# Key and value projections of two cross attentions: float32 products against three float32r products of high and low parts

### What is the reference?

```python
# B = 16, x: (16, 100, 256), ctx_768: (16, 361, 192), float32
def _L0_xattn_ref(latent_q, input_kv, W_Q, W_K, W_V, W_O, ...):   # 8 heads
    lat = layer_norm(latent_q, ln_lat_g, ln_lat_b)
    inp = layer_norm(input_kv, ln_in_g, ln_in_b)
    Q = (lat @ W_Q).reshape(B, Lq, H, dqk)
    K = (inp @ W_K).reshape(B, Lkv, H, dqk)
    V = (inp @ W_V).reshape(B, Lkv, H, dv)
    attn = softmax(einsum('bqhd,bkhd->bhqk', Q, K) * scale)
    out = einsum('bhqk,bkhd->bqhd', attn, V).reshape(B, Lq, V_CH)
    return out @ W_O

def _L1_xattn_ref(x, context, context_mask, Wq, Wk, Wv, Wo):      # 16 heads, masked
    q, k, v = x @ Wq, context @ Wk, context @ Wv                  # then by heads
    scores = where(context_mask, einsum('bhid,bhjd->bhij', q, k) * scale, max_neg)
    out = einsum('bhij,bhjd->bhid', softmax(scores), v)
    return out @ Wo
```

### What was edited?

The transposed context and the weights `wk`, `wv` are each split into a high part (the value rounded to float32r) and a low part (the rest). Each float32 product becomes three float32r products: high weights by high context, low weights by high context, high weights by low context. The key products take 362 columns instead of 361 (the last one is zero). The weights are split once per stage: ACT makes the high part, DVE the low one. The contexts are split once per batch element: ACT writes the high part, POOL subtracts it for the low one. In stage 1 ACT and DVE also still write the float32 `cT`, with ACT now reading the second chunk as well, and the `turn` step stands one batch element further ahead and in another slot. In stage 4 a new step `split` makes the parts three batch elements ahead.

```diff
+THREE = [(0, 0), (1, 0), (0, 1)]
...
 STEPS1 = {
-    (0, 0): [("turn", 0)], (0, 1): [("key", 0), ("stats", 0)], (0, 2): [("key", 1), ("keymid", 0)], (0, 3): [("keymid", 1), ("val", 0)],
-    (1, 0): [("val", 1), ("out", 0)], (1, 1): [("out", 1), ("zstats", 0)], (1, 2): [("val", 2), ("out", 2), ("normctx", 0)], (1, 3): [("norm", 0), ("znorm", 0)],
+    (0, 0): [("stats", 0)], (0, 1): [("key", 0)], (0, 2): [("key", 1), ("keymid", 0)], (0, 3): [("keymid", 1), ("val", 0), ("normctx", 0)],
+    (1, 0): [("val", 1), ("out", 0)], (1, 1): [("out", 1), ("zstats", 0)], (1, 2): [("val", 2), ("out", 2)], (1, 3): [("turn", 0), ("norm", 0), ("znorm", 0)],
...
 def cross: / PE
                 def key(b, i):
                     if i == 0:
-                        for c in range(2):
-                            wait_done(pe, ("turn", b, c))
+                        pe.wait_ge(c_low, b + 1)
+                        if b == 0:
+                            pe.wait_ge(w_low, 1)
                     p, signal = claim_side(("key", b, i))
-                    for k in range(2):
-                        last = mm(p[:, 0:S], w["wk1"][:, k, i * 128:(i + 1) * 128], cT[:, b % 2, k, :], start=(k == 0), stop=(k == 1))
+                    for m, (wp, cp) in enumerate(THREE):
+                        for k in range(2):
+                            last = mm(p[:, 0:SP1], wk_parts[wp][:, k, i * 128:(i + 1) * 128], cT_parts[cp][:, b % 2, k, :], start=(m == 0 and k == 0), stop=(m == 2 and k == 1))
                     last.then_inc(signal, 1)
 
                 def val(b, i):
                     p, signal = claim_side(("val", b, i))
                     j0, J = JT[i]
-                    for k in range(2):
-                        last = mm(p[0:J, 0:D], cT[:, b % 2, k, j0:j0 + J], w["wv1"][:, k, :], start=(k == 0), stop=(k == 1))
+                    for m, (wp, cp) in enumerate(THREE):
+                        for k in range(2):
+                            last = mm(p[0:J, 0:D], cT_parts[cp][:, b % 2, k, j0:j0 + J], wv_parts[wp][:, k, :], start=(m == 0 and k == 0), stop=(m == 2 and k == 1))
                     last.then_inc(signal, 1)
...
 ACT
                         if name == "turn":
+                            what = ("turn", b, 1)
+                            wait_full(act, what)
+                            fn(cT_parts[0][:, b % 2, 1, 0:S], bank_of(what)[0:CK, 0:S], ACT.Identity, bias=in_gb[:, 3:4], scale=in_gb[:, 1:2]).then_inc(c_high, 1)
                             what = ("turn", b, 0)
-                            wait_full(act, what)
+                            fn(cT_parts[0][:, b % 2, 0, 0:S], bank_of(what)[0:CK, 0:S], ACT.Identity, bias=in_gb[:, 2:3], scale=in_gb[:, 0:1])
                             fn(cT[:, b % 2, 0, :], bank_of(what)[0:CK, 0:S], ACT.Identity, bias=in_gb[:, 2:3], scale=in_gb[:, 0:1]).then_inc(done_of(what), 1)
...
+                fn(w_parts[0][:], w_both, ACT.Copy).then_inc(w_high, 1)
...
 POOL
+                        if name == "turn":
+                            for c in range(2):
+                                wait_done(pool, ("turn", b, c))
+                            nc.gpsimd.tensor_tensor(cT_parts[1][:, b % 2, :, 0:S], cT[:, b % 2], cT_parts[0][:, b % 2, :, 0:S].bitcast(F32), ALU.subtract).then_inc(c_low, 1)
...
 DVE
+                dve.wait_ge(w_high, 1)
+                for part in cT_parts:
+                    v.memset(part[:, :, :, S:SP1].bitcast(F32), 0.0)
+                v.tensor_tensor(w_parts[1][:], w_both, w_parts[0][:].bitcast(F32), ALU.subtract).then_inc(w_low, 1)
...
 masked_cross: the same for key, val and the weights, and
+    (3, 0): [("norm", 0)], (3, 1): [("querymid", 0), ("split", 0)],
...
+                        if name == "split":
+                            act.wait_ge(cT_in[b % 3], 16 * (b // 3 + 1))
+                            if b >= 2:
+                                wait_full(act, ("val", b - 2, 2))
+                            fn(cT_parts[0][:, b % 2, :, 0:S], cT[:, b % 3], ACT.Copy).then_inc(c_high, 1)
...
+                        if name == "split":
+                            pool.wait_ge(c_high, b + 1)
+                            nc.gpsimd.tensor_tensor(cT_parts[1][:, b % 2, :, 0:S], cT[:, b % 3], cT_parts[0][:, b % 2, :, 0:S].bitcast(F32), ALU.subtract).then_inc(c_low, 1)
```

More of the change, by code:

```diff
@@ L567, in beside1 @@
     for name, i in STEPS1[hg, slot]:
-        ahead = {"turn": KLEAD1, "key": KLEAD1, "keymid": KLEAD1, "val": KLEAD1, "stats": KLEAD1 + 1, "normctx": KLEAD1 + 1, "zstats": ZLEAD, "znorm": ZLEAD, "out": -1, "norm": -1}[name]
+        ahead = {"turn": KLEAD1 + 1, "key": KLEAD1, "keymid": KLEAD1, "val": KLEAD1, "stats": KLEAD1 + 1, "normctx": KLEAD1 + 1, "zstats": ZLEAD, "znorm": ZLEAD, "out": -1, "norm": -1}[name]
         if 0 <= b + ahead < B:
@@ L601, in cross @@
         cx, cT = sb("cx", [128, 2, 3, DC]), sb("cT", [CK, 2, 2, S])
+        cT_parts = [sb("cT_hi", [CK, 2, 2, SP1], F32R), sb("cT_lo", [CK, 2, 2, SP1], F32R)]
+        w_parts = [sb("w_hi", [CK, 4 * D], F32R), sb("w_lo", [CK, 4 * D], F32R)]
+        wk_parts, wv_parts = ([p[:, at:at + 2 * D].rearrange("p (c n) -> p c n", c=2) for p in w_parts] for at in (0, 2 * D))
+        w_both = packed[0:CK, C * D:C * D + 4 * D]
         kpieces, krest = sb("kpieces", [128, 2, C, 3, SP1], BF16), sb("krest", [128, C, S])
@@ L626, in cross @@
         stack_in = [sem(f"stack_in{i}") for i in range(KSLOTS1)]
+        c_high, c_low, w_high, w_low = sem("c_high"), sem("c_low"), sem("w_high"), sem("w_low")
         kp_out, qp_out = [sem("kp_out0"), sem("kp_out1")], sem("qp_out")
@@ L806, in _ @@
                     val(2, i)
+                turn(3)
                 for h in range(8):
@@ L926, in _ @@
                 do([("turn", 1, 0), ("key", 1, 0), ("key", 1, 1), ("keymid", 1, 0), ("keymid", 1, 1), ("val", 1, 0), ("val", 1, 1), ("val", 1, 2)])
-                do([("turn", 2, 0), ("key", 2, 0), ("key", 2, 1), ("keymid", 2, 0), ("keymid", 2, 1), ("val", 2, 0), ("val", 2, 1), ("val", 2, 2)])
+                do([("turn", 2, 0), ("key", 2, 0), ("key", 2, 1), ("keymid", 2, 0), ("keymid", 2, 1), ("val", 2, 0), ("val", 2, 1), ("val", 2, 2), ("turn", 3, 0)])
                 for u in range(2 * B):
@@ L966, in do @@
                     for name, b, i in steps:
-                        if name == "keymid":
+                        if name == "turn":
+                            for c in range(2):
+                                wait_done(pool, ("turn", b, c))
+                            nc.gpsimd.tensor_tensor(cT_parts[1][:, b % 2, :, 0:S], cT[:, b % 2], cT_parts[0][:, b % 2, :, 0:S].bitcast(F32), ALU.subtract).then_inc(c_low, 1)
+                        elif name == "keymid":
                             pool.wait_ge(k_mid, 2 * b + i + 1)
@@ L981, in _ @@
                 pool.wait_ge(const_in, 32)
-                do([("stats", 0, 0), ("zstats", 0, 0), ("zstats", 1, 0), ("zstats", 2, 0), ("zstats", 3, 0), ("keymid", 0, 0), ("keymid", 0, 1)])
-                do([("stats", 1, 0), ("querymid", 0, 0), ("stats", 2, 0), ("zstats", 4, 0), ("zstats", 5, 0), ("zstats", 6, 0), ("keymid", 1, 0), ("keymid", 1, 1)])
-                do([("stats", 3, 0), ("zstats", 7, 0), ("keymid", 2, 0), ("keymid", 2, 1)])
+                do([("stats", 0, 0), ("zstats", 0, 0), ("zstats", 1, 0), ("zstats", 2, 0), ("turn", 0, 0), ("zstats", 3, 0), ("keymid", 0, 0), ("keymid", 0, 1)])
+                do([("stats", 1, 0), ("querymid", 0, 0), ("turn", 1, 0), ("stats", 2, 0), ("keymid", 1, 0), ("keymid", 1, 1), ("zstats", 4, 0), ("zstats", 5, 0), ("turn", 2, 0), ("zstats", 6, 0)])
+                do([("keymid", 2, 0), ("keymid", 2, 1), ("stats", 3, 0), ("zstats", 7, 0), ("turn", 3, 0)])
                 for hg in range(2):
@@ L1063, in do @@
                             what = ("turn", b, 1)
-                            wait_full(dve, what)
+                            dve.wait_ge(c_high, b + 1)
                             v.tensor_scalar(cT[:, b % 2, 1, :], bank_of(what)[0:CK, 0:S], in_gb[:, 1:2], in_gb[:, 3:4], ALU.mult, ALU.add).then_inc(done_of(what), 1)
@@ L1099, in _ @@
                 dve.wait_ge(w_in, 16)
-                do([("turn", 0, 0), ("znorm", 2, 0), ("znorm", 3, 0), ("key", 0, 0), ("key", 0, 1), ("stats", 1, 0), ("turnx", 0, 0), ("query", 0, 0), ("query", 0, 1)])
-                do([("normctx", 1, 0), ("turn", 1, 0), ("key", 1, 0), ("key", 1, 1), ("stats", 2, 0), ("zstats", 4, 0), ("normctx", 2, 0), ("zstats", 5, 0), ("znorm", 4, 0), ("zstats", 6, 0), ("znorm", 5, 0), ("znorm", 6, 0)])
-                do([("stats", 3, 0), ("zstats", 7, 0), ("normctx", 3, 0), ("turn", 2, 0), ("key", 2, 0), ("key", 2, 1), ("znorm", 7, 0)])
+                dve.wait_ge(w_high, 1)
+                for part in cT_parts:
+                    v.memset(part[:, :, :, S:SP1].bitcast(F32), 0.0)
+                v.tensor_tensor(w_parts[1][:], w_both, w_parts[0][:].bitcast(F32), ALU.subtract).then_inc(w_low, 1)
```

(43 more changed lines are left out.)

### Where does the old version spend its time?

How to read it: one execution, slowest core, us unless ns; L and a number is a source line. 1 busy time by engine, 2 the same in 40 slices (tenths; PEclk the granted TensorE clock), 3 DMA queues, 4 the chain that set the end, 5 groups by cost and what they waited for, 6 DMA issues and landing times. The chain is left out here.

```text
span 1543.7 us, 28500 instructions
## 1 busy us (share of the span) xinstructions
PE 1279.7 (83%) x11025; PEld 885.6 (57%) x11025; DVE 805.9 (52%) x1824; ACT 553.0 (36%) x1071; POOL 536.2 (35%) x702
## 2 busy tenths in 40 slices
PE   6999994797989896963899856999999958778893
PEld 4766762465656574532566633666666648566672
DVE  3576684565545463551455553656666626423336
ACT  3343431343324333531333323555555523222222
POOL 4343453342323222131555521333233211344435
PEclk8587565899879797766898977999999977889996
DMA  5422101553333421004332126534444231211114
GB/s 168 127 82 74 49 1 63 169 159 113 111 107 110 124 83 40 0 4 135 97 93 69 34 87 158 147 112 138 120 130 121 67 124 60 84 56 55 48 32 128
DMA packets 93462, 141.97 MB, mean 92 GB/s; under 512 B 11207, under 2 KB 73870, under 8 KB 92818
## 3 DMA queue, kind: packets, MB, share of 16 engines
q1 hardware_dynamic: 85474, 127.76, 28.5%
q0 software_dynamic: 3072, 7.48, 1.5%
q10 hardware_dynamic: 4784, 4.91, 1.1%
HBM read 100.83 MB, written 40.01 MB: 91 GB/s over the span
## 5 line engine op out<-in xcount | busy, mean ns | idle before, releaser
L2212 DVE TENSOR_REDUCE c_shift<-c_pa 100x1 f32<-100x361 f32 x256 | 133.6, 529 | 73.4 <-PE c_pa L1937 70.8
L2143 ACT ACTIVATE c_pT<-c_pb,c_colbias 128x400 f32<-128x400 f32 (+1 forms) x192 | 113.8, 593 | 93.6 <-PE c_pb L1949 93.2
L2164 POOL TENSOR_TENSOR c_dshift<-c_ident,c_shift 100x400 bf16<-100x400 f32 x64 | 54.5, 852 | 124.6 <-DVE c_shift L2212 124.6
L1009 DVE TENSOR_REDUCE c_shift<-c_pa 100x1 f32<-100x361 f32 x128 | 66.6, 526 | 55.3 <-PE c_pa L718 54.9
L1937 PE MATMUL c_pa<-c_kstack,c_qstack 97*100 97x361 bf16 x256 | 85.3, 339 | 11.8 <-DMA c_qstack<-c_qp 11.7
L387 POOL TENSOR_TENSOR s_dshift<-s_ident,s_shift 100x400 bf16<-100x400 f32 x64 | 55.1, 861 | 106.4 <-DVE s_shift L481 106.4
L936 ACT ACTIVATE c_pT<-c_pb 128x400 f32<-128x400 f32 (+1 forms) x96 | 48.3, 503 | 93.7 <-PE c_pb L731 93.4
L1659 POOL TENSOR_TENSOR s_dshift<-s_ident,s_shift 100x400 bf16<-100x400 f32 x64 | 54.5, 854 | 73.9 <-DVE s_shift L1715 73.4
L1963 PE MATMUL c_po<-c_pT,c_vx 128*32 128x100 f32 (+1 forms) x1536 | 72.3, 261 | 0.0
L1949 PEld LDWEIGHTS c_pb<-c_qstack,c_kstack 96*128 96x128 bf16 (+1 forms) x768 | 59.8, 109 | 17.4 <-issue 1.5
L1642 ACT ACTIVATE s_pT<-s_pb 100x400 f32<-100x400 f32 x64 | 32.2, 503 | 104.2 <-PE s_pb L1513 104.1
(11 more groups left out here) (345 smaller groups left out, 3371.6 us busy)
## 6 DMA issues: line engine op xcount, KB each, us to landing
c_kstack<-c_kp SPq DMA_DIRECT2D x192, 181.0 KB, 3.3
c_kp<-c_kpieces SPq DMA_DIRECT2D x32, 543.0 KB, 4.3
s_qstack<-s_qp SPq DMA_DIRECT2D x48, 200.0 KB, 3.9
s_kstack<-s_kp SPq DMA_DIRECT2D x48, 200.0 KB, 3.8
c_qstack<-c_qp SPq DMA_DIRECT2D x48, 200.0 KB, 3.7
s_qp<-s_qpieces SPq DMA_DIRECT2D x8, 600.0 KB, 3.4
s_kp<-s_kpieces SPq DMA_DIRECT2D x8, 600.0 KB, 5.0
c_qp<-c_qpieces SPq DMA_DIRECT2D x8, 600.0 KB, 4.9
```

The lines of the kernel that those rows point to most:

```text
L1009: v.tensor_reduce(shift[:, b % 2, h:h + 1], bank_of(("head", b, h))[0:T, 0:S], AX, ALU.max).then_inc(done["pa"], 1)
L2143: fn(pT[0:J, u % 3, j, :], bank_of(what)[0:J, 0:GT], ACT.Exp, bias=colbias[0:J, j, b:b + 1], scale=0.25).then_inc(done["pb"], 1)
L2212: v.tensor_reduce(shift[:, b % 2, h:h + 1], bank_of(("head", b, h))[0:T, 0:S], AX, ALU.max).then_inc(done["pa"], 1)
```

### How long did it take before?

| what | value |
|---|---|
| time, median of 3 (lowest to highest) | 1551.59 us (1529.31 to 1555.51) |
| profiled execution: its time, its span | 1545.51 us, 1543.7 us |
| mean granted clock of TensorE | 0.847 |
| busy of the span: PE, DVE, ACT, POOL | 1279.7, 805.9, 553.0, 536.2 us |
| key products of stage 1 (L685), 128 records of 361 columns | 56.1 us busy |
| value products of stage 1 (L692), 128 and 64 records of 256 columns | 36.2 and 16.5 us busy |
| key products of stage 4 (L1905), 128 records | 47.6 us busy |
| value products of stage 4 (L1912), 128 and 64 records | 32.8 and 16.4 us busy |
| POOL product of 100x400 in stage 4 (L2164), mean of one | 852 ns |
| ACT exponential of 128x400 in stage 4 (L2143), mean of one | 593 ns |
| DVE maximum of 100x361 in stage 4 (L2212), mean of one | 529 ns |
| longest single waits of PE at L718, stage 1 between 380 and 580 us | 2 waits, 13.4 us, the longest 7.0 us |

### What was expected?

TensorE was taken to bound both cross attentions, the second almost wholly; 1551.6 us, less 29 saved (15 in stage 4, 14 in stage 1), plus 7 for the starts, gave 1530 us, range 1508 to 1549.

### What happened to the run time?

Change in run time: +4.2%.

The changed kernel takes 1601.35 us (median of 4 runs, 1596.77 to 1615.15), beside 1543.95 us for the kernel before (median of 4). It is slower: ratio 1.042, 95% interval 1.0292 to 1.0547. That is 1603.65 over 1539.07 us, the means with one slow run of the kernel before, 1555.51 us, left out; the two medians alone give 1.037. The profiled execution took 1605.17 us, with a span of 1603.4 us.

A forecast was written before the change was run, and what follows sets the result against it.

The forecast's parts named there:

- That TensorE bounds the second cross attention: Second cross attention (stage 4): TensorE busy 98.22 of 100 us at clock 1.00, so time saved comes off nearly in full.
- The saving per element: Keys and values of both cross attentions: six float32r records replace four, saving 0.96 us per batch element at full clock.
- That the first cross attention gives nearly as much: Stage 1: 14 us saved over 16 elements, at lower clock with about a fifth hidden in waits; stage 4 saves 15.
- In the steady part ACT and POOL have room for some 2 us more per element: Both cross attentions' steady part: ACT busy 53.83 and POOL 30.15 of 100 us, so the added work fits.
- a late POOL as the way to 1585 us: Both stages: low parts delay POOL's diagonals, TensorE waits about 2 us per element, ending near 1585 us; slower chance 0.05.
- The granted clock: Both cross attentions: clock 0.86 in one and 1.00 in the other blurs the result by some 10 us either way.
- What the longer starts cost: Start of both stages: first keys wait for weight and context splits, two chains in stage 4, three in stage 1; roughly 7 us.

### Why was the prediction wrong?

The main cause of the slowdown: the low part of each context is made by a chain over ACT and POOL that ends just after TensorE wants it for the keys. TensorE stood idle for 1.58 us at six elements in the loop of the first cross attention and for 0.81 to 2.54 us at 13 elements in that of the second, and after the longer ones of these waits (four of the six, and all three of 2.54 us) its granted clock fell to 0.50, the 1.2 GHz level, for some 9 to 14 us. With nothing changed but the slot in which the parts are made, one step earlier in the first cross attention and two in the second, the ratio to the kernel before went from 1.042 (1601.35 us) to 1.0065 (1551.78 us); with the float32 products of the kernel before behind the same waits it was 1.0568 (1624.96 us). The failed step of the prediction is the one that put the work on ScalarE (ACT) and GpSimd (POOL) at nothing because both had room.

Point by point:

- That TensorE bounds the second cross attention, and that its time comes off the span there: right. With the parts made earlier, and so without the waits, 260 us of that loop had TensorE busy for 255.77 us at a clock of 1.00, and an element took 18.05 us in place of 18.93.
- The saving per element, forecast at 0.96 us from the float32r products of the experts stage: nearly right, 0.88 us measured in the second cross attention. A key output fell from 1.46 to 1.25 us between its neighbours, by 0.21 us where 0.24 were forecast. That the first cross attention gives nearly as much is not shown: with the parts made earlier its loop was 281.6 us in one profile and, with the same loop, 292.2 us in another, beside 292.3 us before. The Trainium skill's page "FP8 and Floating Point Precision", section "TensorE Precision Notes", says that true float32 takes 4 passes through the array. By that rule three products replace four passes, and the trace agrees on the direction: the key output's time fell by 14%, less than the quarter of its passes.
- "In the steady part ACT and POOL have room for some 2 us more per element": this is the step that failed. The room was there, POOL was busy for 36.02 of 100 us of the second cross attention afterwards, but room says nothing of when the result comes. It was put at nothing without following that chain to the key that reads it. In the second cross attention ACT's copy (0.79 us) and POOL's subtraction (1.58 us) came one after the other, ending after the time of the key, and at every fourth element POOL first had 1.70 us of query pieces to do. In the first, three writes on ACT (about 0.65 us each) and 1.58 us on POOL stood between the transposes and the key two slots on. The prediction named a late POOL as the way to 1585 us, but by its diagonals and not by the part that the keys read, and gave it 5%.
- The granted clock was held for noise of 10 us either way. It was as large a part of the loss as the waits, and in the first cross attention the larger part. Of the second cross attention's loop, 320.7 us long, 15.7 us were waits for the low part, and 5% of it, 16 us, was the clock's fall from 1.00 to 0.95, against 14 us that the products saved. In the first, TensorE's idle time in the loop rose from 31.2 to 35.5 us only, while the loop grew by 19.5 us, from 292.3 us at a clock of 0.90 to 311.8 us at 0.81. Some of the clock is indeed noise: with the parts made earlier it was 0.92 in one profile and 0.88 in another with the same loop. The Trainium skill's page "TensorE: Matmul & The Clock Gate", section "HAM oscillation — how this bites in real kernels", describes a loop in which a wait throttles the engine and the next block starts cold, every time round; the traces here agree for the waits of 2.54 us, each followed by a clock of 0.50 for over 9 us, but not for every wait: none of the ten of 0.8 us was followed by a fall.
- What the longer starts cost was put at 7 us and measured at 16.3 us in the changed kernel: 6.5 us in the first cross attention and 9.8 us from the end of the stage before the second to its loop. The estimate added up the durations on ACT and POOL. It left out that VectorE (DVE), which now splits the weights first, waits for them ahead of its other steps of the second cross attention: its fill of one row of the query stack, 10.72 us long, began 15.8 us behind the end of the stage before, in place of 6.7, and TensorE's transposes waited 9.36 us in place of 4.40. With the first elements back in float32 and the weights split after them, the two starts and the gap ahead of the second were 20.9 us shorter in the profile than with the parts made earlier alone, and the ratio went from 1.0065 to 0.9924. The clock of the first start varied as well (0.73 in the changed kernel, 0.59 with the parts made earlier, 0.82 with both); what it costs there was not isolated.

The measured terms: the products are worth 0.88 us an element at full clock, 28 us in all if nothing hid them; the starts take back some 16 to 20 us; the waits in the loops and the clock after them cost 3.5% of 1544 us, some 55 us, by the two ratios 1.042 and 1.0065, the first with an interval from 1.0292 to 1.0547. These do not add up to the loss of 57 us: by 28 and 20 us, the kernel with the parts made earlier should lie 8 us under the kernel before, and it lay 10 us above. In its profile the loops were 17.5 us shorter and not 28, and the stages whose code is the same 10.8 us longer (306.2 and 295.6 us, beside 299.0 and 292.0), at a lower clock. Why they were is open.

### What carries over to other kernels?

When a change puts a new producer ahead of TensorE, count the chain from its input to the consumer in slots, at the slot in which other work shares its engine, and place it a slot earlier than it seems to need; the busy share of the engines doesn't show this. Where TensorE runs at full clock, price a new wait at its length and, if the clock falls after it, half of the stretch that follows at the lower level: here that made the loss in the second cross attention about twice the waits, though only three of its 13 waits were followed by a fall. Look too at what an engine's list has behind a new wait at the start of a stage: a long instruction that nobody thought of moves with it. A gain of 0.9 us an element is worth taking only where the pipeline's start doesn't pay more for it than the loop gives.

### What did the runs show that was not expected?

An idle stretch of 1.58 us could be followed by the lower clock: idle until 434.66 us, a clock of 0.98 up to 436.5, then 0.50 past 445. It happened after four of the six such waits in the first cross attention. The kernel before had one like it, a wait of 1.86 us until 396.53 us and a clock of 0.50 from 397.5 to 407.5. None of the ten waits of 0.8 us in the second was followed by a fall, and the three of 2.54 us all were, once from before the wait's end on. In the changed kernel the clock then stayed at the lower level for some 9 to 14 us with TensorE at work nearly throughout. How long it stayed there was not the same from one execution to the next: in the first cross attention's loop with the parts made earlier, a wait of 6.58 us was followed by a clock of 0.50 until 372 us, 3 us past its end, and in the kernel with the first elements in float32 on top of that, whose loop is the same, one of 6.92 us until 379.5 us, 17 us past its end.
